# Keeping the first layer's tensors in SBUF, and moving a projection and the GroupNorm moments into the stages before them

**Profiler page.** One profiled execution on the slowest core, in us unless ns is written; L12 is line 12 of the kernel. 1 busy time (PEld: TensorE's weight loads), 2 busy tenths in 40 slices (PEclk: granted clock), 3 DMA queues, 4 the chain that ended last, 5 costly groups with the idle time before them and its releaser, 6 DMA issues. The chain is left out here.

```text
span 3306.3 us, 41616 instructions; the slowest of 8 cores (3293.7 to 3306.3 us)
## 1 busy us (share of the span) xinstructions
PE 2720.1 (82%) x12464; PEld 1496.8 (45%) x12464; DVE 2627.3 (79%) x5476; ACT 1963.0 (59%) x4387; POOL 1126.7 (34%) x966
## 2 busy tenths in 40 slices
PE   6744577777774989799999999999999968586999
PEld 4511233333332556344444444444444435356676
DVE  6947799999996336599999999999999738833343
ACT  2346455555552322599999999999999603111332
POOL 3100599999994221400000000000000013430555
PEclk9965799999997989679999999999999989795999
DMA  2144999898976005801012101121010020155640
GB/s 81 49 140 162 208 224 209 215 208 206 212 187 178 0 32 135 229 22 25 20 43 44 43 17 29 43 44 44 12 33 5 5 70 0 37 161 123 112 80 12
DMA packets 136734, 305.71 MB, mean 92 GB/s; under 512 B 60958, under 2 KB 66362, under 8 KB 123614
## 3 DMA queue, kind: packets, MB, share of 16 engines
q1 hardware_dynamic: 136508, 303.05, 36.9%
HBM read 230.48 MB, written 72.97 MB: 92 GB/s over the span
## 5 line engine op out<-in xcount | busy, mean ns | idle before, releaser
L2139 ACT ACTIVATE at_junk<-at_ps,at_nmax 128x464 bf16<-128x464 f32 (+1 forms) x1080 | 694.7, 674 | 25.5 <-DVE at_nmax L2197 22.0
L2208 DVE SCALAR_TENSOR_TENSOR at_w<-at_ps,at_e 128x464 f32<-128x464 f32 (+1 forms) x1080 | 676.4, 628 | 18.5 <-PE at_ps L2040 15.0
L2197 DVE TENSOR_REDUCE at_nmax<-at_ps 128x1 f32<-128x464 f32 (+1 forms) x1080 | 680.8, 634 | 11.4 <-PE at_ps L2040 10.7
L2130 ACT ACTIVATE at_e<-at_ps 128x464 f32<-128x464 f32 (+1 forms) x1080 | 585.7, 547 | 37.2 <-PE at_ps L2040 34.8
L2040 PE MATMUL at_ps<-at_k,at_q 96*128 96x464 f32 (+3 forms) x1080 | 489.6, 466 | 81.1 <-ACT at_junk L2139 55.8
L777 POOL TENSOR_TENSOR ss_read<-ss_state,ss_cb 128x768 f32<-128x768 f32 x288 | 515.2, 1810 | 47.5 <-DVE ss_state L943 36.6
L2040 PE MATMUL at_ps<-at_q,at_k 128*128 128x464 f32 (+1 forms) x1080 | 455.0, 421 | 3.5 <-ACT at_junk L2139 3.1
L2021 POOL TENSOR_SCALAR at_vs<-at_v,at_drec 128x32 f32<-128x32 f32 x216 | 78.4, 363 | 1070.7 <-DVE at_drec L2223 1070.7
L871 ACT ACTIVATE ss_ps<-ss_dt,ss_a_rate 128x768 f32<-128x768 f32 x288 | 260.5, 905 | 279.4 <-DVE ss_state L943 277.1
L839 PE MATMUL ss_ps<-ss_read,ss_idn 128*128 128x512 f32 (+1 forms) x1152 | 421.4, 489 | 0.0
L2040 PE MATMUL at_ps<-at_gi,at_gj 128*128 128x464 f32 (+1 forms) x1080 | 406.5, 376 | 0.0
(11 more groups left out here) (261 smaller groups left out, 3832.5 us busy)
## 6 DMA issues: line engine op xcount, KB each, us to landing
ss_cb<-c_rows SPq DMA_DIRECT2D x576, 192.0 KB, 4.8
split<-qk_p SPq DMA_DIRECT2D x12, 1152.0 KB, 5.6
at_q<-split SPq DMA_DIRECT2D x36, 288.0 KB, 5.6
at_k<-split SPq DMA_DIRECT2D x36, 288.0 KB, 8.1
u<-ci_ut SPq DMA_DIRECT2D x6, 1152.0 KB, 4.2
si_ut<-u SPq DMA_DIRECT2D x2, 3456.0 KB, 21.2
dt<-si_dt SPq DMA_DIRECT2D x6, 1152.0 KB, 4.6
du<-si_ut SPq DMA_DIRECT2D x6, 1152.0 KB, 4.6
```

Of the source, the lines that this page charges most:

```text
L2130: act.activation(e[:, n % EB, 0:chunks[c][1]], bank(SCORE_B, t, c), ACT.Exp).then_inc(s_keys_exped, 1)
L2139: act.activation(junk[:, n % ALL, 0:chunks[c][1]], score_bank(t, c), ACT.Exp, bias=nmax[:, p, tile, c:c + 1], accum_out=zsum[:, p, tile, c ...
L2197: dve.tensor_reduce(nmax[:, h % 2, tile, c:c + 1], score_bank(t, c), AX.X, ALU.max, negate=True).then_inc(s_max_taken, 1)
L2208: dve.scalar_tensor_tensor(w[:, t % WB, part(c)], bank(GATE, t, c), 1.0, e[:, n % EB, 0:chunks[c][1]], ALU.mult, ALU.mult, accum_out=dpart ...
```

**Old kernel.**

| | us |
|---|---|
| median of 3 executions | 3346.99 (3315.32 to 3404.98) |
| profiled execution: time, span of its slowest core | 3308.1, 3306.3 |
| spans of the 8 cores | 3293.7 to 3306.3 |
| mean granted TensorE clock, share of full | 0.922 to 0.924 |
| PE, DVE, ACT, POOL busy, share of the span | 82%, 79%, 59%, 34% |

**Computes.**

```python
def _gn(v, G=32, eps=1e-5):                       # v: B, H, W, C
    g = v.reshape(B_, H_, W_, G, C_ // G)
    m = jnp.mean(g, axis=(1, 2, 4), keepdims=True)
    s = jnp.var(g, axis=(1, 2, 4), keepdims=True)
    return ((g - m) / jnp.sqrt(s + eps)).reshape(v.shape)

# layer 0: x = x + ss2d(_gn(x)),  768 inner channels in K = 4 groups of 192
xc = silu(depthwise_conv3x3(x @ in_proj_w.T) + conv_b)
f0, f1 = ch[:, 0], transposed(ch[:, 1])           # the four scan orders
f2, f3 = flipped(ch[:, 2]), flipped(transposed(ch[:, 3]))
dts, Bs, Cs = split(einsum('bkdl,kcd->bkcl', xs, x_proj_weight))
dts = softplus(einsum('bkrl,kdr->bkdl', dts, dt_projs_weight) + bias)
h = h * exp(dt_t * A) + (dt_t * u_t) * B_t        # scan over 2304 tokens, 16 states
y_t = sum_n(h * C_t) ;  y = y + Ds * u            # then put back in picture order
y = (y - mu) * rsqrt(var + 1e-5) * out_norm_w + out_norm_b   # over 768 channels
out = y @ out_proj_w.T
# layer 1: x = x + gated_attention(_gn(x)) @ W_proj,  12 heads of 32
# layer 2: x = x + box_filter(_gn(x))
# layer 3: x = x + attention with relative positions(_gn(x))
```

**Patch.** One buffer of six tiles, `home`, is held in SBUF over the whole first layer. The convolution writes u into it, the scan inputs and the scan read u from it, and ScalarE writes each third of y over the u of that third. To make room, `x` is given up during the scan (its space holds du, later the states) and is read from the input again in the out-norm, and the convolution's weights and group matrix lie in tiles of `home` that are not yet written. The out-norm uses the tile that is in picture order as it is, and turns the five others in two passes of rows (16, then 32), four pieces on VectorE and three on ScalarE. The output projection of the gated attention moves into the attention's own stage: the rows of heads 0 to 9 are read back during the last two heads, the last two heads are stored straight into the operand, and the sum uses all eight PSUM banks. The moments of the GroupNorms in front of the attention and of the box filter are taken behind each piece of x as it is written.

```diff
-    def __init__(self, ph, x, eps=1e-5):
-        self.x, self.eps = x, eps
-        self.gm = ph.sb("gm", [128, CT, C])
-        self.stats = ph.sb("stats", [128, CT, self.CHUNKS, 6])
+    def __init__(self, ph, x, gm=None, moments=None, eps=1e-5):
+        self.x, self.eps, self.taken = x, eps, moments is not None
+        self.stats = moments if self.taken else ph.sb("stats", [128, CT, self.CHUNKS, 6])
...
-        for t in range(CT):
-            if s_x is not None:
-                dve.wait_ge(s_x[t], 16)
-            for c, (at, w) in enumerate(spans(L, L // self.CHUNKS)):
-                last = dve.bn_stats(self.stats[:, t, c, :], self.x[:, t, at:at + w])
-        self.link(dve, last)
+        if not self.taken:
+            for t in range(CT):
+                if s_x is not None:
+                    dve.wait_ge(s_x[t], 16)
+                for c, (at, w) in enumerate(spans(L, L // self.CHUNKS)):
+                    last = dve.bn_stats(self.stats[:, t, c, :], self.x[:, t, at:at + w])
+            self.link(dve, last)
...
-        wi = ph.sb("wi", [128, NT, CT, 128])
+        wi = home[:, NT - 1, :].rearrange("p (n t m) -> p n t m", n=NT, t=CT)
...
-                for n in range(NT):
-                    sp.wait_ge(s_silu, NC * (n + 1))
-                    sp.dma_start(u[n], ut[:, n % 2, :]).then_inc(s_out[n % 2], 16)
-                for r in range(2):
-                    sp.wait_ge(s_out[r], 16 * NT // 2)
...
-                        last = act.activation(scan_view(ut[lo:hi, n % 2, :], k)[:, y:y + h, :],
+                        last = act.activation(scan_view(home[lo:hi, n, :], k)[:, y:y + h, :],
...
-def scan_inputs(nc, u, w_x, w_dt, params, dt_out, du_out, b_out, c_out):
+def scan_inputs(nc, home, x, w_x, w_dt, params, dt_out, du_out, b_out, c_out):
...
-        ut = ph.sb("ut", [128, PAIRS, KINDS, L])
+        du = x[:, 0:2, :]
...
-                for k in range(PAIRS):
-                    sp.dma_start(ut[:, k, :, :], u_v[k]).then_inc(s_u[k], 16)
...
+                            last = pe.matmul(bank(c)[:, 0:w], wx[:, k, t, :], home[:, KINDS * k + t, at:at + w],
...
-
-                    dve.tensor_tensor(ut[:, k, t, :], dt[:, j % 2, :], ut[:, k, t, :], ALU.mult).then_inc(s_du, 1)
+                    if j >= 2:
+
+                        dve.wait_ge(s_du_out[j % 2], 16 * (j // 2))
+                    dve.tensor_tensor(du[:, j % 2, :], dt[:, j % 2, :], home[:, j, :], ALU.mult).then_inc(s_du, 1)
...
-        state = ph.sb("state", [128, STATES, HL])
+        state = x[:, 0:2, :].rearrange("p t (s n) -> p (t s) n", n=HL)
...
-                def store(g):
-
-                    sp.wait_ge(s_y_taken, g + 1)
-                    j, h = g // TH, g % TH
-                    sp.dma_start(y[j, :, HL * h:HL * (h + 1)], yt[:, g % 2, :]).then_inc(s_out[g % 2], 16)
-
-                kinds = ((dt, dt_in), (du, du_in), (ut, u))
+                kinds = ((dt, dt_in), (du, du_in))
...
-                        if s == NS - 2 and g:
-                            store(g - 1)
-                        if s in (7, 10, 13) and j + 1 < NT:
+                        if s in (7, 11) and j + 1 < NT:
                             if j and h == 0:
 
                                 sp.wait_ge(s_decay, PER_TILE * j)
                                 sp.wait_ge(s_drive, by_vector(PER_TILE * j) - 1)
                                 sp.wait_ge(s_pool_drive, PER_TILE * j // BLOCK)
-                                sp.wait_ge(s_skipped, TH * j)
-                            piece(j + 1, h, *kinds[(s - 7) // 3])
+                            piece(j + 1, h, *kinds[(s - 7) // 4])
...
-                        last = pe.matmul(y_ps[:, at:at + w], skip[:, j, :],
-                                         ut[:, j % 2, HL * h + at:HL * h + at + w], start=True, stop=False,
+                        pe.matmul(y_ps[:, at:at + w], skip[:, j, :],
+                                         home[:, j, HL * h + at:HL * h + at + w], start=True, stop=False,
-                    last.then_inc(s_skipped, 1)
...
-                    if g >= 2:
-
-                        act.wait_ge(s_out[g % 2], 16 * (g // 2))
-                    act.activation(yt[:, g % 2, :], y_ps, ACT.Copy).then_inc(s_y_taken, 1)
+                    j, h = g // TH, g % TH
+                    act.activation(home[:, j, HL * h:HL * (h + 1)], y_ps, ACT.Copy).then_inc(s_y_taken, 1)
...
-def norm_project(nc, y, norm_w, norm_b, w_out, x, eps=1e-5):
+def norm_project(nc, home, x0, norm_w, norm_b, w_out, x, moments, eps=1e-5):
+
+    straight = [n for n in range(NT) if all(k == 0 for _, _, k in halves(n))]
+    turned = [n for n in range(NT) if n not in straight]
+    pieces = [(n, lo, hi, k) for n in turned for lo, hi, k in halves(n)]
+    by_scalar = [p for p in pieces if p[1] or p[0] == turned[1]]
+    by_vector = [p for p in pieces if p not in by_scalar]
+    PASSES = [(0, 16), (16, H)]
 
     with Phase(nc, "np") as ph:
-        raw = ph.sb("raw", [128, 2, L])
-        yr = ph.sb("yr", [128, NT, L])
+        yr = ph.sb("yr", [128, len(turned), L])
...
+        def source(j, m):
+            tile = home[:, j, :] if j in straight else yr[:, turned.index(j), :]
+            return tile[:, m * CH:(m + 1) * CH]
+
+        def turn(engine, piece, rows):
+
+            n, lo, hi, k = piece
+            y0, y1 = rows
+            return engine(yr[lo:hi, turned.index(n), :].rearrange("p (y x) -> p y x", x=W)[:, y0:y1, :],
+                          scan_view(home[lo:hi, n, :], k)[:, y0:y1, :])
+
+        def landed(engine, m):
+            done = 1 + next(i for i, (_, y1) in enumerate(PASSES) if (m + 1) * CH <= y1 * W)
+            engine.wait_ge(s_turned_v, done)
+            engine.wait_ge(s_turned_a, done)
...
-                for n in range(NT):
-                    if n >= 2:
-
-                        sp.wait_ge(s_turned, n - 1)
-                    sp.dma_start(raw[:, n % 2, :], y[n]).then_inc(s_y_loaded[n % 2], 16)
+                for t in range(CT):
+                    sp.dma_start(x[:, t, :], x0[t * 128:(t + 1) * 128, :]).then_inc(s_x[t], 16)
...
-                        dve.tensor_tensor(yc[:, m % 3, j, :], yr[:, j, m * CH:(m + 1) * CH], pm[:, :],
+                        dve.tensor_tensor(yc[:, m % 3, j, :], source(j, m), pm[:, :],
...
+                        if m == 0:
+                            dve.wait_ge(s_x[o], 16)
                         old = x[:, o, m * CH:(m + 1) * CH]
                         dve.wait_ge(s_projected, CT * m + o + 1)
                         dve.tensor_tensor(old, po[(CT * m + o) % 2][:, :], old, ALU.add).then_inc(s_sum, 1)
-
-                for n in range(NT):
-                    dve.wait_ge(s_y_loaded[n % 2], 16 * (n // 2 + 1))
-                    for lo, hi, k in halves(n):
-                        last = dve.tensor_copy(yr[lo:hi, n, :].rearrange("p (y x) -> p y x", x=W),
-                                               scan_view(raw[lo:hi, n % 2, :], k))
-                    last.then_inc(s_turned, 1)
-                dve.wait_ge(s_turned, NT)
+                    dve.wait_ge(s_sum, CT * (m + 1))
+                    for o in range(CT):
+                        dve.bn_stats(moments[:, o, m, :], x[:, o, m * CH:(m + 1) * CH])
+
+                for rows in PASSES:
+                    for piece in by_vector:
+                        last = turn(dve.tensor_copy, piece, rows)
+                    last.then_inc(s_turned_v, 1)
...
+                for rows in PASSES:
+                    for piece in by_scalar:
+                        last = turn(lambda dst, src: act.activation(dst, src, ACT.Copy), piece, rows)
+                    last.then_inc(s_turned_a, 1)
...
-def project_out(nc, tag, att, w, bias, x, width):
-
-    SW = min(SWP, width // 2)
-    NCW = width // SW
-    with Phase(nc, f"po{tag}") as ph:
-        a = ph.sb("a", [128, CT, width])
-        wt = ph.sb("wt", [128, CT, C])
-        bi = ph.sb("bi", [128, CT])
-        ps = [ph.psum(f"ps{r}", [128, SW]) for r in range(2)]
-        s_w, s_mm, s_sum, s_a = (ph.sem(n) for n in "w matmul sum a".split())
-
-        with nc.Block() as block:
-
-            @block.sync
-            def _(sp):
-                sp.dma_start(wt[:, :, :], w.rearrange("(t p) m -> p t m", p=128)).then_inc(s_w, 16)
-                sp.dma_start(bi[:, :], bias.rearrange("(t p) -> p t", p=128),
-                             allow_slow_non_contiguous=True).then_inc(s_w, 16)
-                sp.dma_start(a[:, :, :], att.rearrange("(t p) n -> p t n", p=128)).then_inc(s_a, 16)
-
-            @block.tensor
-            def _(pe):
-                pe.wait_ge(s_w, 32)
-                pe.wait_ge(s_a, 16)
-                for m in range(NCW * CT):
-                    c, o = m // CT, m % CT
-                    if m >= 2:
-
-                        pe.wait_ge(s_sum, m - 1)
-                    for t in range(CT):
-                        last = pe.matmul(ps[m % 2][:, :], wt[:, t, o * 128:(o + 1) * 128], a[:, t, c * SW:(c + 1) * SW],
```

(128 more changed lines are left out.)

31 lines of the change are left out of this document (10 added, 21 removed).

**After the run.** The kernel now needs 2.4% less time.

The changed kernel takes 3242.78 us (median of 4 executions, 3240.3 to 3248.28). Its ratio to the kernel before is 0.9755, 95% interval 0.9721 to 0.9789: faster by 2.4%. Beside it the kernel before took 3315.32, 3316.38, 3346.99 and 3404.98 us; executions like the last, several per cent longer with a lower granted clock on the cores of one die, occur with several of the kernels here, and the ratios leave them out. The profiled execution took 3244.1 us, against 3308.1 us before.

What follows compares the result with a forecast made beforehand. Stages in a row with barriers put boundary gaps on the path. Terms 17 + 2 + 25 - 1.4 + 8.4 + 5.5 + 17 sum to about 73 us; against a 3347 us median it expected 3256 us, range 3225 to 3292.

Steps and rivals of the forecast that it cites:

- Boundary of convolution and scan inputs: Before the scan inputs: VectorE's 31.63 us idle, waiting for u from DRAM, falls to about 15; gain about 17 us.
- The scan as saturated: In the scan: VectorE is busy 675 of 691 us, so removing u's loads and y's stores gives only about 2 us.
- the strongest rival: At the boundaries and inside stages: lighter traffic made the gain, gaps explaining less than 20 us; no chance given.
- Boundary of scan and out-norm: From scan to out-norm: TensorE's 36.68 us idle shrinks, first mean 10 to 13 us after the scan; gain about 25 us.
- The moments: Before the two later GroupNorms: 8.4 us each; 7 us net goes at the first, about 5.5 at the box stage.
- The projection: At the projection: TensorE's 19.9 us wait for attended rows shrinks to the last head's stores; gain about 17 us.
- The way to miss that the prediction named: Hidden transfers are waited for, turning is slow: half of 73 us lost, 45 us new waits, near 3355 us.

**Why the prediction was right, and where one of its terms was wrong.**

The prediction said 3256 us, 3225 to 3292, faster by about 2.2%, with a sum of 73 us. The kernel took 3242.78 us, faster by 2.4% (ratio 0.9755, 0.9721 to 0.9789).

The main cause is that three waits for data on their way through DRAM, each behind a barrier between stages, are gone. Before the change VectorE and TensorE stood idle there: 31.7 us after the convolution, 41.6 us from the last scan to the first mean of the out-norm, 18.6 us between the first attention and its projection (medians over the cores). After it they were 14.1, 12.9 and 4.0 us. That is 61 of the 71 us by which the box filter starts earlier. With the round trips of u and y alone put back, the first two gaps were 31.6 and 39.3 us and the box filter started 44.5 us later; with the projection alone put back in a stage of its own, its gap was 17.4 us and the box filter started 15.1 us later. The moments, taken late again, gave back 3.8 and 4.4 us. Undone one at a time, the parts come to 67.8 of the 70.8 us.

Step by step:

- **Boundary of convolution and scan inputs, 17 us expected.** Measured 17.5. The remaining 14.1 us are the barrier, the small loads, the first products and a copy, as reckoned (15).
- **The scan as saturated, 2 us expected with its shorter start.** It measured 3.0 us less, its start 0.6 and the scan inputs 1.4, all within what cores of one execution differ by (the scan took 680.4 to 689.1 us on the cores before). VectorE is busy 675 us of the scan before and after, so removing transfers could not buy more: with all of the old transfers put back but none of the waits, the scan took 684.5 us instead of 682.0, at 208 instead of 188 GB/s, and the box filter started 6.2 us later. That answers the strongest rival, that lighter traffic made the gain: at most 6 of the 71 us are its.
- **Boundary of scan and out-norm, 25 us expected, the first mean 10 to 13 us after the scan.** Measured 28.7 us and 12.9. Turning all five tiles on VectorE in one pass made the gap 18.6 us, so the split and the first pass of 16 rows are worth 5.7 us; with the round trip of y put back and the split kept, the gap was 39.3 us. What ends the gap now is the arrival of the stage's weights, 1152 KB of output weights and two small vectors (TensorE waits 9.37 us for them on the slowest core). There the first 16 rows of every tile were turned at 1024.74 us and the first product started at 1027.31, though the first mean reads none of these weights. On four of the eight cores the product came 2.6 to 3.7 us after the turning in this way and the gap was 13.8 to 14.9 us; on the other four it came within 0.7 us and the gap was 11.8 to 12.0.
- **The moments, 8.4 us less at the attention with 1.4 us lost in the out-norm, and 5.5 us at the box filter: the term that missed.** Measured 3.8 and 4.1 us, with 0.2 us lost in the out-norm, 7.7 net instead of 12.5. (The last three statistics, 1.5 us, run behind the last write of x and are already in the 3.8, so 7.0 is what that number was to be.) What failed is the step that took the statistics alone for the cost at these barriers. I looked at the 8.4 us of statistics and at GpSimd's two memsets of the box filter's padding beside them, and not at the load that was issued at the same barrier: the matrix of group means, which TensorE needs for the first step behind the statistics. Before the change it landed under the statistics and showed in no wait; with them gone TensorE waits for it. In the changed kernel's box stage it is issued at 2656.24 us and TensorE starts on it at 2660.28, 4.0 us later. With the matrix kept in SBUF, 15.6 us became 12.0 at the attention and 15.2 became 11.0 at the box filter; with the statistics back behind the barrier both were 19.4 to 19.6. The memsets were the second limit, not the first: only with the matrix in SBUF did ScalarE wait for them, 3.9 us, which ate the gain there. The load therefore costs the attention 3.6 us and the box filter's start only about 1 us: in the changed kernel the second memset ends at 2668.85 us and ScalarE starts at 2669.93.
- **The projection, 17 us expected.** Measured 14.6 us, and 0.7 us in its products. From the last head's copy to the first product there are 4.0 us, in which its four stores are issued and land; 17 of 19.9 us had left 3 for that. So this term was too high as well. The rows read back during the last two heads cost the attention nothing (1440.8 us with them, 1440.9 without).
- **The way to miss that the prediction named**, hidden transfers becoming waits of 45 us, did not come: the output weights, with the two vectors behind them, are waited for, but within the 10 to 13 us that had been allowed, and the attended rows and x are not waited for at all. The new wait that cost a term was for a load that the prediction did not name, the group matrix.

The terms that were too low (28.7 for 25, the 5 us in and around the scan for 2) and those that were too high (7.7 for 12.5, 14.6 for 17) nearly cancel: 70.8 us at the start of the box filter against 73. That the sum came out so close is partly luck. The time came out 13 us below the 3256 predicted because the 73 us were taken from 3329, a point between the profiled execution's 3308.1 us and the median of 3346.99; taken from 3308.1 they would have given 3235, 8 us too low.

The Trainium skill, DMA: Bandwidth & Descriptors, section "Anatomy of one DMA", has a transfer issued by GpSimd cost about 2 us fixed plus its bytes at 436 GB/s, the fixed part mostly the wait for the write to be confirmed. For the 576 KB group matrix that would be an estimate of 3.4 us, though here SyncE issues it. The trace shows 4.0 us from the issue to TensorE's start in the box stage, with three more loads issued behind it, and 3.9 to 4.2 us in 14 of the 16 such places (two stages on 8 cores), so the trace agrees roughly; the other two, in front of the attention on cores 2 and 4, took 5.7 and 5.1 us.

**What to carry to other kernels.**

In a kernel of stages with barriers, read every stage's first operation of the engine that sets its pace and what ended the idle time before it: a tensor kept on chip is worth just that gap, less the barrier and the small loads that stay, and almost nothing inside a stage whose engine is saturated. When work is moved out from behind a barrier, list all that was issued at that barrier, the loads too: what the moved work covered becomes the next wait, and in the kernel before it shows as an issue but in no row of waits. Take such a gain from marks on all cores where the whole time varies more than the term in question.

**What the runs showed that I had not expected.**

**The last attention differs between cores by 10 us in one execution of one kernel.** From the shift of the box filter to the end core 0 of the changed kernel takes 562.6 us and core 2 572.6, which made core 2 the slowest; up to the start of the last stage both take 237.5 us. The windows of the first 120 us of that stage, core 0 and then core 2:

```profile
2897.00:3017.00 120.00, 91.87 (x511) 80.51 (x511) 41.74 (x93) 29.13 (x49) 23.46 (x17) 0.67 0.68 135
```

```profile
2907.00:3027.00 120.00, 95.48 (x451) 85.82 (x451) 41.51 (x92) 22.13 (x41) 14.04 (x11) 0.56 0.69 135
```

At the same DMA share core 2 had a mean granted clock of 0.56 against 0.67, and got through 451 matmuls instead of 511 although TensorE was busy longer. The clock records of the two cores are alike from before the stage's start on, the lower of the two levels (1.2 of 2.4 GHz) with two short rises of 3.4 us, up to the third low stretch: that lasts 13.7 us on core 0 and 41.0 us on core 2. All 8 cores of that execution line up by it. Cores 0, 1, 5 and 6 had 14 us there and took 562.6 to 563.2 us from the shift to the end, core 7 had 24 us and took 566.5, core 4 had 14 us twice and took 569.0, cores 2 and 3 had 41 us and took 572.6 and 572.9. The Trainium skill, TensorE: Matmul & The Clock Gate, part 1, says that the throttled state is the default and that activity releases it. These rows do not settle whether activity made the difference between the cores: TensorE was busy for longer on core 2 (95.48 against 91.87 us), but got through fewer matmuls. Why one core stayed low for longer these runs do not show. The differences behind the shift in the experiments go the same way: in the kernel with both round trips back, the cores took from 562.6 us there, at a mean granted clock of 0.888, to 591.8 us, at 0.809. So a term of 4 us has to be read from marks and not from whole times.

**A tenth of the scan's transfers more or less costs next to nothing.** With 208 or 188 GB/s the scan took 684.5 and 682.0 us, less than the spread between the cores of one execution (680.4 to 690.4 us with the traffic; without it 680.4 to 685.8 in the changed kernel, and 680.6 to 690.5 in that with the group matrix kept in SBUF).
